# All causal masks of the row maxima by VectorE, with a fixed number of maxima units and of products per key block

**Profile.** The page is one execution under the profiler, slowest core; times in us unless marked ns, Lnnn a source line. Parts: engine busy times, 40 slices in busy tenths (PEclk is TensorE's granted clock), DMA queues, the critical chain, the costliest instruction groups (busy, mean ns, idle before and its releaser), DMA issues.

```text
span 1042.9 us, 18191 instructions
## 1 busy us (share of the span) xinstructions
PE 993.4 (95%) x5858; PEld 586.4 (56%) x5858; DVE 823.6 (79%) x2060; ACT 526.2 (50%) x1027; POOL 262.7 (25%) x290
## 2 busy tenths in 40 slices
PE   5999999999877999999999999999997999999998
PEld 4778878887654333333333333333332777777776
DVE  6776867686865888898899888888947788888775
ACT  4225432543132677777777777777767432323210
POOL 1012211222324122222111121121323534345211
PEclk9999999999987899999999999999988999999999
DMA  7201101131141222222222223222220211110001
GB/s 229 72 1 62 61 13 48 61 96 47 40 120 63 62 73 74 74 74 70 64 60 59 59 60 74 73 73 74 62 86 1 53 61 61 60 35 26 21 21 41
DMA packets 55058, 64.28 MB, mean 62 GB/s; under 512 B 13777, under 2 KB 37313, under 8 KB 54977
## 3 DMA queue, kind: packets, MB, share of 16 engines
q1 hardware_dynamic: 54384, 62.47, 21.0%
q10 hardware_dynamic: 592, 0.80, 0.2%
HBM read 41.30 MB, written 21.23 MB: 60 GB/s over the span
## 4 chain that ended last, share of the span: by engine, by line
PE 86%; DVE 6%; issue 3%; ACT 2%; DMA 1%; POOL 1%; SPq 0%; DVEq 0%; POOLq 0%; ACTq 0%
PE bank L346 38%; PE bank L1467 14%; PE bank L1451 14%; PE bank L1293 13%; PE bank L338 2%; PE bank L785 2%; PE bank L1296 1%; ACT b_probs L1430 1%; DMA v_all<-L_ffn_w_experts 1%; DVE b_neg L1324 1%; PE bank L736 1%; DVE bank L1321 1%; DVE c_acc L982 1%; DVE a_acc L982 0%; DVE a_st L301 0%
## 5 line engine op out<-in xcount | busy, mean ns | idle before, releaser
L1430 ACT ACTIVATE b_probs<-bank 128x512 f32<-128x512 f32 (+1 forms) x608 | 312.9, 576 | 121.5 <-PE bank L1451 117.0
L1324 DVE TENSOR_REDUCE b_neg<-bank 128x1 f32<-128x512 f32 (+2 forms) x352 | 223.6, 684 | 36.5 <-PE bank L1293 20.5
L1293 PE MATMUL bank<-b_ks,b_qs 96*128 96x512 bf16 (+3 forms) x768 | 235.1, 336 | 15.7 <-DVE b_neg L1324 6.0
L1451 PE MATMUL bank<-b_qs,b_ks 99*128 99x512 bf16 (+3 forms) x768 | 222.9, 333 | 2.3 <-ACT b_probs L1430 1.9
L346 PE MATMUL bank<-we,a_xt 128*128 128x512 f32 x768 | 188.4, 399 | 1.7 <-DVE a_acc L982 1.7
L346 PE MATMUL bank<-we,c_xt 128*128 128x512 f32 x768 | 187.9, 399 | 1.3 <-DVE c_acc L982 1.3
L1403 POOL TENSOR_SCALAR_AFFINE_SELECT b_probs<-b_probs 128x512 f32<-128x512 f32 x128 | 81.9, 640 | 361.5 <-ACT b_probs L1430 361.4
L1467 PE MATMUL bank<-b_probs,b_vs 128*32 128x512 f32 (+3 forms) x1536 | 166.1, 505 | 1.2 <-POOL b_probs L1403 1.0
L346 PEld LDWEIGHTS bank<-we,c_xt 128*128 128x128 f32 x768 | 141.6, 188 | 33.0 <-DVE c_acc L982 1.8
L1321 DVE CUSTOM_DVE_ANT_0 bank<-bank,b_below 128x384 f32<-128x384 f32 (+1 forms) x256 | 153.6, 643 | 6.4 <-PE bank L1293 4.4
L346 PEld LDWEIGHTS bank<-we,a_xt 128*128 128x128 f32 x768 | 141.6, 189 | 29.7 <-DVE a_acc L982 1.1
(11 more groups left out here) (137 smaller groups left out, 945.2 us busy)
## 6 DMA issues: line engine op xcount, KB each, us to landing
b_qs<-q_parts SPq DMA_DIRECT2D x96, 128.0 KB, 3.0
b_ks<-k_parts SPq DMA_DIRECT2D x96, 128.0 KB, 3.1
q_parts<-a_part SPq DMA_DIRECT2D x16, 384.0 KB, 2.7
k_parts<-a_part SPq DMA_DIRECT2D x16, 384.0 KB, 2.6
att_num<-b_oev SPq DMA_DIRECT2D x64, 64.0 KB, 2.2
c_num<-att_num SPq DMA_DIRECT2D x8, 512.0 KB
c_rec<-att_rec SPq DMA_DIRECT2D x16, 256.0 KB
out<-xs SPq DMA_DIRECT2D x8, 512.0 KB, 3.1
```

The source lines that it names most:

```text
L1293: last = nc.tensor.matmul(ms[bank][:, a * width:(a + 1) * width], qs[g.u][0:ROWS, c, i * P:(i + 1) * P], ks[g.u][0:ROWS, c, lo:lo + width] ...
L1324: dve.tensor_reduce(dst, ms[bank][:, 0:len(heads) * width].rearrange("p (h w) -> p h w", w=width), AX.X, ALU.max, negate=True).then_inc(mr ...
L1430: act.activation(probs[b % 3][:, heads[0]:heads[0] + hp, 0:width], es[exp_bank(g, unit)][:, 0:hp * width].rearrange("p (h w) -> p h w", w= ...
L1451: last = nc.tensor.matmul(es[exp_bank(g, unit)][:, a * width:(a + 1) * width], ks[g.u][:, c, j * P:(j + 1) * P], qs[g.u][:, c, first_q:fir ...
```

**Timings so far.**

- median of three runs: 1047.03 us (1046.46 to 1047.04)
- the profiled execution: own time, span: 1044.62 us, 1042.9 us
- granted TensorE clock, mean of the span: 0.977
- TensorE matmul busy: 993.4 us (95%)
- VectorE busy: 823.6 us (79%)
- ScalarE busy: 526.2 us (50%)
- GpSimd busy: 262.7 us (25%)
- share of TensorE in the chain that ended last: 86%

**Task.**

```python
# x: (4, 1024, 256); 16 heads of 16 columns
x = x + 0.5 * ffn(layernorm(x))          # 8 experts, the best 2 of each token
x = x + attention(layernorm(x))
x = x + 0.5 * ffn(layernorm(x))

def attention(target):                   # the part that the change touches
    q, k, v = split(target @ w_qkv)      # to (b, h, t, 16)
    scores = einsum('bhqd,bhkd->bhqk', q, k) / sqrt(16)
    causal = arange(t)[:, None] >= arange(t)[None, :]
    scores = scores * causal - (1 - causal) * 1e10
    attn = softmax(scores)
    out = einsum('bhqk,bhkd->bhqd', attn, v)
    return layernorm(out @ w_proj + b_proj + target) * gamma + beta
```

**Patch.** The mask matmuls on TensorE are gone; every diagonal unit is read by one masked reduction per head on VectorE. `MAXIMA` gives the number of maxima units in each of the 12 key blocks (39 in all), `paced` spreads them among the block's units, and `PRODUCTS` gives for each block a position and how many blocks of products are put there, starting two blocks behind (`BEHIND`). The probabilities get a fourth buffer; the values and the output buffers go from three to two, and the SBUF layout changes accordingly. The waits on `summed` follow from that.

```diff
--- before.py
+++ after.py
@@ -54,6 +54,13 @@


 INVERT_AT = 30
+
+
+
+MAXIMA = (3, 3, 2, 3, 5, 4, 4, 3, 4, 3, 4, 1)
+MAXIMUM_FIRST = (1, 1, 1, 1, 0, 0, 1, 1, 1, 0, 0, 1)
+BEHIND = -2
+PRODUCTS = ((0, 0), (1, 2), (3, 1), (6, 1), (8, 2), (8, 1), (0, 0), (7, 2), (8, 1), (0, 0), (2, 1), (0, 1))


 def at(events):
@@ -1136,6 +1143,17 @@
             for c in range(0, GH, hp)]


+def paced(exps, maxima, maximum_first):
+
+
+    steps, done = [], 0
+    for n in range(exps):
+        due = [done + k for k in range(maxima - done) if (done + k + 1 - maximum_first) * exps <= n * maxima]
+        steps += [True] * len(due) + [False]
+        done += len(due)
+    return steps + [True] * (maxima - done)
+
+
 def exp_units():

     return [[range(c, c + CH // width) for c in range(0, GH, CH // width)] for _, _, _, width in key_blocks()]
@@ -1176,18 +1194,18 @@


     assert (NG - 1) % 3 == 0
-    qs, ks, vs = [None] * 3, [None] * 3, [None] * 3
+    qs, ks, vs = [None] * 3, [None] * 3, [None] * 2
     for u in (1, 2):
         qs[u], ks[u] = sb(f"qs{u}", [MROWS, GH, SEQ], BF16), sb(f"ks{u}", [MROWS, GH, SEQ], BF16)
-    for u in (1, 2):
-        vs[u] = sb(f"vs{u}", [P, KT, GH, SLOT])
-    probs = [sb(f"probs{n}", [P, GH, CH]) for n in range(3)]
-    oev = [sb(f"oev{u}", [P, SEQ]) for u in range(3)]
-    den = [sb(f"den{u}", [P, SEQ // SLOT]) for u in range(3)]
-    rcp = [sb(f"rcp{u}", [P, SEQ // SLOT]) for u in range(3)]
     turned = sb("turned", [GH * KT, P])
     turned_rest = sb("turned_rest", [GH * KT, P])
     mparts = [sb(f"mparts{u}", [GH * KT, 3, P], BF16) for u in range(3)]
+    probs = [sb("probs0", [P, GH, CH])]
+    vs[1] = sb("vs1", [P, KT, GH, SLOT])
+    probs += [sb(f"probs{n}", [P, GH, CH]) for n in range(1, 4)]
+    oev = [sb(f"oev{u}", [P, SEQ]) for u in range(2)]
+    den = [sb(f"den{u}", [P, SEQ // SLOT]) for u in range(3)]
+    rcp = [sb(f"rcp{u}", [P, SEQ // SLOT]) for u in range(3)]
     vs[0] = sb("vs0", [P, KT, GH, SLOT])
     qs[0], ks[0] = sb("qs0", [MROWS, GH, SEQ], BF16), sb("ks0", [MROWS, GH, SEQ], BF16)
     neg1 = [sb(f"neg1{u}", [P, GH, KT]) for u in range(3)]
@@ -1258,14 +1276,15 @@
     def copy_values(pool, g):

         src = s.v_all[:, ds((g.n // HGS) * KT, KT), ds((g.n % HGS) * (GH * HD), GH * HD)]
-        pool.tensor_copy(vs[g.u][:, :, :, 0:HD], src.rearrange("p j (c r) -> p j c r", r=HD)).then_inc(v_copied, 1)
+        pool.tensor_copy(vs[g.n % 2][:, :, :, 0:HD], src.rearrange("p j (c r) -> p j c r", r=HD)).then_inc(v_copied, 1)

     def ones(pool, u):

-        pool.memset(vs[u][:, :, :, HD:SLOT], 1.0).then_inc(vones, 1)
-        pool.wait_ge(vones, at(2 * u + 1))
+        if u < 2:
+            pool.memset(vs[u][:, :, :, HD:SLOT], 1.0).then_inc(vones, 1)
+            pool.wait_ge(vones, at(2 * u + 1))
         pool.memset(ks[u][ROWS:MROWS, :, :], 1.0).then_inc(vones, 1)
-        pool.wait_ge(vones, at(2 * u + 2))
+        pool.wait_ge(vones, at(min(2 * u + 2, 5)))

     def ready_group0(pool):
@@ -1291,10 +1310,7 @@
         i, lo, width, heads, diagonal = munits[n]
         for a, c in enumerate(heads):
             last = nc.tensor.matmul(ms[bank][:, a * width:(a + 1) * width], qs[g.u][0:ROWS, c, i * P:(i + 1) * P],
-                                    ks[g.u][0:ROWS, c, lo:lo + width], start=True, stop=not diagonal or len(heads) == 1)
-            if diagonal and len(heads) > 1:
-                last = nc.tensor.matmul(ms[bank][:, (a + 1) * width - P:(a + 1) * width], s.ident_b[:],
-                                        masked_b[:], start=False, stop=True)
+                                    ks[g.u][0:ROWS, c, lo:lo + width], start=True, stop=True)
         last.then_inc(mscore, 1)

     def max_read(dve, entry, position, bank):
@@ -1317,9 +1333,12 @@
         i, lo, width, heads, diagonal = munits[n]
         dst = neg1[g.u][:, heads[0]:heads[0] + len(heads), i:i + 1] if lo == 0 else \
             neg2[g.u][:, heads[0]:heads[0] + len(heads), i - CH // P:i - CH // P + 1]
-        if diagonal and len(heads) == 1:
-            dve.tensor_tensor_reduce(ms[bank][:, 0:width], ms[bank][:, 0:width], below[:, CH - width:CH], -1.0, 3.0e38,
-                                     ALU.add, ALU.min, dst.rearrange("p a b -> p (a b)")).then_inc(mread, 1)
+        if diagonal:
+            for a in range(len(heads)):
+                part = ms[bank][:, a * width:(a + 1) * width]
+                last = dve.tensor_tensor_reduce(part, part, below[:, CH - width:CH], -1.0, 3.0e38, ALU.add, ALU.min,
+                                                dst[:, a, :])
+            last.then_inc(mread, 1)
         else:
             dve.tensor_reduce(dst, ms[bank][:, 0:len(heads) * width].rearrange("p (h w) -> p h w", w=width), AX.X,
                               ALU.max, negate=True).then_inc(mread, 1)
@@ -1355,9 +1374,9 @@
             sp.wait_ge(o_copied, at(2 * g.n + 2))
             for c in range(GH):
                 sp.dma_start(s.att_num[ds(head + c * HD, HD), ds(tok, SEQ)],
-                             oev[g.u][SLOT * c:SLOT * c + HD, :]).then_inc(stored[g.u], 16)
+                             oev[g.n % 2][SLOT * c:SLOT * c + HD, :]).then_inc(stored[g.u], 16)
                 sp.dma_start(den[g.u][SLOT * c:SLOT * (c + 1), :],
-                             oev[g.u][SLOT * c + HD:SLOT * c + HD + 1, :]).then_inc(den_placed[g.u], 16)
+                             oev[g.n % 2][SLOT * c + HD:SLOT * c + HD + 1, :]).then_inc(den_placed[g.u], 16)

         def store_inverse(g):
             tok = (g.n // HGS) * SEQ
@@ -1398,12 +1417,12 @@
                 if b in sel_blocks:
                     pool.wait_ge(expd, at(nexp * g.n + unit0[b + 1]))
                     pool.sem_inc(apart, 1)
-                    part = probs[b % 3][:, :, 0:P]
+                    part = probs[b % 4][:, :, 0:P]

                     pool.affine_select(out=part, in_=part, compare_op=ALU.is_ge, fill=0.0, base=0,
                                        pattern=[[0, GH], [1, P]], channel_multiplier=-1).then_inc(kept, 1)
                 if b == 4 and exists(g + 1):
-                    pool.wait_ge(summed, at(nkb * (g.n - 1)))
+                    pool.wait_ge(summed, at(nkb * g.n))
                     copy_values(pool, g + 1)
                 lead_step(lead, g, b)
@@ -1412,12 +1431,11 @@
     def scalar(act, lead):
         def copy_out(g, half):
             act.wait_ge(summed, at(nkb * g.n + (4 if half == 0 else nkb)))
-            if isinstance(g.turn, int) and g.turn == 0:
-                pass
-            else:
-                act.wait_ge(stored[g.u], at(16 * GH * g.turn))
-                act.wait_ge(den_placed[g.u], at(16 * GH * g.turn))
-            act.activation(oev[g.u][:, half * CH:(half + 1) * CH], os_[half][:], ACT.Copy).then_inc(o_copied, 1)
+            if exists(g + (-2)):
+                old = g + (-2)
+                act.wait_ge(stored[old.u], at(16 * GH * (old.turn + 1)))
+                act.wait_ge(den_placed[old.u], at(16 * GH * (old.turn + 1)))
+            act.activation(oev[g.n % 2][:, half * CH:(half + 1) * CH], os_[half][:], ACT.Copy).then_inc(o_copied, 1)

         def slot(g):
             for b, (j, half, start, width) in enumerate(keys):
@@ -1425,9 +1443,9 @@
                     unit = unit0[b] + n
                     act.wait_ge(escore, at(nexp * g.n + unit + 1))
                     if n == 0:
-                        act.wait_ge(summed, at(nkb * g.n + b - 2))
+                        act.wait_ge(summed, at(nkb * g.n + b - 3))
                     hp = len(heads)
-                    act.activation(probs[b % 3][:, heads[0]:heads[0] + hp, 0:width],
+                    act.activation(probs[b % 4][:, heads[0]:heads[0] + hp, 0:width],
                                    es[exp_bank(g, unit)][:, 0:hp * width].rearrange("p (h w) -> p h w", w=width),
                                    ACT.Exp, scale=SCALE).then_inc(expd, 1)
                 if b == 1 and exists(g + (-1)):
@@ -1464,35 +1482,38 @@
             if j == 0:
                 pe.wait_ge(o_copied, at(2 * g.n - 1 + half))
             for c in range(GH):
-                last = nc.tensor.matmul(os_[half][SLOT * c:SLOT * (c + 1), start:CH], vs[g.u][:, j, c, :],
-                                        probs[b % 3][:, c, 0:width], start=(j == 0),
+                last = nc.tensor.matmul(os_[half][SLOT * c:SLOT * (c + 1), start:CH], vs[g.n % 2][:, j, c, :],
+                                        probs[b % 4][:, c, 0:width], start=(j == 0),
                                         stop=(j == (half + 1) * CH // P - 1))
             last.then_inc(summed, 1)

         first_scores(pe, FIRST[-1], len(first_stream))
-        pe.wait_ge(vones, at(6))
+        pe.wait_ge(vones, at(5))

         def slot(g):
             lead_step(lead, g, -1)
             entries = list(enumerate(stream(g)))
+            block = BEHIND
             for b in range(nkb):
-                for n in range(len(eunits[b])):
-                    exp_unit(g, b, n)
```

(29 more changed lines are left out.)

**Effect.** Change in run time: -2.2%.

| | before | after |
|---|---|---|
| median of six runs | 1047.03 us (1046.06 to 1047.27) | 1023.52 us (1021.96 to 1024.88) |
| profiled execution: own time, span | 1044.62 us, 1042.9 us | 1024.88 us, 1023.2 us |
| granted TensorE clock, mean | 0.977 | 0.975 |
| matmuls | 5858 | 5602 |
| one group, in the middle of attention | 28.10 us | 26.25 us |

The ratio of after to before is 0.9777, 95% interval 0.9764 to 0.979: 23.5 us less. The group's period is read from the recurrence of one product block in the chain of waits. Over the 13 full groups that the prediction counts, 1.85 us each is 24 us, so the repeated group accounts for the gain.

What follows compares the result with a forecast made beforehand. TensorE was taken to bound the kernel, VectorE close behind. Per group 28.1 - 27.15 - 0.4 leaves about 0.55 us, 7 us over 13 full groups: 1040 us predicted, range 1032 to 1051.

Steps and rivals of the forecast that it cites:

- The mask matmuls were put at 0.96 us: TensorE in mid-attention: mask matmuls hold 3.4% of 200 us, 6.8 us, so 0.96 us per 28.1 us group.
- A masked head: VectorE's masked reduction of one head: estimated 0.38 us at 256 columns and 0.25 us at 128.
- the feared floor: VectorE's narrow masked instructions might not shrink with width, staying near 0.38 us; VectorE then needs about 27.8 us per group.
- The sum for VectorE: VectorE per group: about 25.1 us busy plus 1.5 us for masked reductions, 26.6 us, still under TensorE.
- TensorE without the masks: TensorE in mid-attention: without mask matmuls it needs about 27.15 us per group, where the group took 28.1 us.
- New waiting on the banks: The three banks between TensorE and VectorE: 0.4 us per group of new waiting allowed, as VectorE's slack falls to 0.5 us.
- the fixed number of maxima per key block: Order of maxima in attention: said, with the fourth probs buffer, to smooth the order; no size given.
- TensorE was to stay the bound: Attention groups: TensorE bounds the kernel; VectorE stands close behind, its slack falling from 3 us to 0.5 us.
- Nothing was added for the buffers: Shared value and output buffers: they wait for work long done, so no time was added.
- The strongest way to the other side: Narrow-mask floor on VectorE plus 0.5 us bank waits: 28.5 us per group, 1052 us; slower by over 0.2% given 0.22.

**Why the prediction was wrong: the way was right, the size a third.**

The change made the kernel 23.5 us faster (1047.03 to 1023.52 us), where 7 us, and at best 15 us, had been forecast. The main cause is the order of TensorE's work, not the masks. One group of heads took 28.10 us before and 26.25 us after. With the new order alone, masks left on TensorE, it was 26.97 us and the kernel 1034.23 us; with the masks moved alone, in the old order, it was 28.54 us and the kernel 1051.31 us, slower than before. The two halves don't add: the masks' removal is worth minus 0.44 us per group in the old order and plus 0.72 us in the new one.

Step by step, the group went from 28.10 to 28.54 us with the masks on VectorE, and stayed there with the new buffers. It fell to 26.78 us (1030.28 us for the kernel) when the number of maxima units per key block (scores computed for the row maxima, which VectorE reads) and the places of the products were changed. It fell to 26.25 us when twelve stretches of products were merged into nine.

In what follows, a late start is the time from one matmul's start to the next one's, less the first one's columns over 2.4 GHz; those behind scores of the group in hand are added up over one group, those ahead of products left out. Point by point:

- The mask matmuls were put at 0.96 us of TensorE per group. Right as TensorE's own work: one starts 0.06 us after another, 16 per group, and with them put back into the new kernel they held 3.5% of the chain of waits. It was no measure of the gain, which depended on who waited for VectorE.
- A masked head was put at 0.25 us of VectorE at 128 columns and 0.38 us at 256. Right to the hundredth; the feared floor isn't there. The sum for VectorE, 26.6 us per group, is what the masks alone gave (93.4% of 28.54 us is 26.65 us). In the new order it was too high: 98.27% of 26.25 us is 25.8 us. The order lowers VectorE's busy time by itself: with the masks left on TensorE it went from 25.1 to 24.5 us for the same work. That instructions which follow closely overlap more, and that overlap counts once, would explain it.
- TensorE without the masks was said to need 27.15 us per group. This step failed. It took a chain of matmuls without a gap to be work that must be done. The kernel before had pauses that the lengths of the matmuls cover: 0.87 us per group in late starts, part of it waits on VectorE's banks (starts 0.29 to 0.34 us apart where 0.17 is due), and twelve changes from scores to products, at 0.24 us each. The change took 0.9 us out of the 27.15 us. With the new pace and places, and still twelve stretches of products, the group was at 26.78 us, 0.37 us less; merging them to nine took the other 0.53 us.
- New waiting on the banks was put at 0.4 us per group. This term failed too. For the masks alone it was far too small: 1.38 us of waiting came (late starts of 2.25 us, where the kernel before has 0.87). For the whole change it was too large: the late starts went down to 0.60 us. The prediction named the fixed number of maxima per key block as something that smooths, and gave it no number. With the old pace in the new kernel, one maxima unit behind each unit of the group in hand, the group took 28.64 us, 2.39 us more, and the kernel 1059.65 us.
- TensorE was to stay the bound, with VectorE just under it. Right as far as it was tried: with the narrow masks left out VectorE fell from 98.3 to 93.8% busy, and the kernel stayed at 1023.69 us. Two late starts of 0.14 and 0.19 us behind VectorE's wide reads were there in both.
- Nothing was added for the buffers. Right for the old order: with the new buffers and the masks on VectorE it had the 28.54 us per group of the masks alone, and 1053.29 us. Whether the new order needs the fourth probabilities buffer was not tried.
- The strongest way to the other side was 28.5 us per group and 1052 us, from a floor under narrow masked instructions. Its terms, 27.8 and 0.5 us, add up to 28.3 us. The masks alone came out at 28.54 us and 1051.31 us, but that is luck: there is no floor, and the time went into waits.

Why the pace matters so much is read from the order and was not tested by itself. In narrow key blocks a unit of the group in hand costs TensorE less, 0.17 us at 384 columns where 512 take 0.22, and one maxima unit for each hands VectorE its 0.64 to 1.0 us units faster than it reads them. With the masks on VectorE this falls together with the units of four and two heads and the small steps behind the transpose, from 509.6 to 514.3 us in the run with the masks alone, and the three banks are then full. In the kernel after, the products of two key blocks, 1.85 us in which TensorE asks for no bank, stand just there:

TensorE and VectorE of the kernel after, from two timelines (start, length, engine, line, operation). L1485 is the products, L1469 the scores of the group in hand, L1305 the transpose, L1339 the masked reduction and L1321 the first small step behind the transpose.

```profile
552.14 0.38 PE L1469 MATMUL bank<-b_qs,b_ks 99*128 99x512 bf16 x1
552.45 1.92 PE L1485 MATMUL bank<-b_probs,b_vs 128*32 128x512 f32 x16
554.31 0.28 PE L1305 MATMUL bank<-ident,b_neg 128*32 128x128 f32 x1
554.43 0.38 PE L1469 MATMUL bank<-b_qs,b_ks 99*128 99x512 bf16 x1
```

```profile
551.98 0.29 DVE L1339 CUSTOM_DVE_ANT_0 bank<-bank,b_below 128x128 f32<-128x128 f32 x1
...
554.09 0.46 DVE L1339 CUSTOM_DVE_ANT_0 bank<-bank,b_below 128x256 f32<-128x256 f32 x1
...
554.63 0.28 DVE L1321 COPY b_turned<-bank 32x128 f32<-32x128 f32 x1
```

VectorE reads eight narrow heads from 551.98 to 554.47 us while TensorE multiplies from 552.45 to 554.31 us. That the double products alone would not do is shown by the run at the old pace, which has them too, but two maxima units earlier. At that pace merging the products gained nothing: the group took 28.64 us with nine stretches and 28.54 us with twelve, and the late starts were 0.72 us longer with nine, as much as three stretches cost. Which single number of the schedule carries the 2.39 us was not taken apart.

**What to carry to other kernels.**

A chain of back-to-back matmuls is not a floor: compare the time between starts with columns over the granted clock, and count what is over, before calling TensorE's share fixed. When two engines are both about 90% busy or more and share few banks, mean loads decide little; moving work to the second engine must be judged together with where in the order that work falls, and the two have to be timed together, as the moved work alone lost 5 us here where both won 23.5 us. A high busy share of the second engine isn't yet a bound: take work off it and see whether the time moves.

**What the hardware showed that was not expected.**

- A stretch of products (128*32 in the rows, f32) amid scores (96*128 and 99*128, bf16) costs TensorE about 0.1 us ahead of it (0.31 us to the next start, not 0.22) and 0.15 us inside (1.00 us for one key block, 1.85 us for two). With three more of them the group grew by 0.53 us, while 0.17 us of late starts went away.
- One masked reduction per head costs VectorE 0.25 us at 128 columns and 0.38 us at 256 when they follow each other, with the read of the accumulator running under the next one.
- VectorE ran at 98.3% busy for 300 us, and taking 4.5 us of every 100 off it did not change the time.
